# Pair products of a Taylor attention in square blocks, split between GpSimd and VectorE

## The diff under test

The 120 pairs are no longer made as 15 products, each of one feature by all that follow it, but as square blocks: one of 8x8, two of 4x4, four of 2x2, and the eight neighbours (0,1), (2,3), ... as one more. The order of the feature rows follows, and the table of forms is built from the same list. GpSimd makes the 8x8 block, VectorE the other seven products, at the head of its own rows. GpSimd's products with the denominators and its sum of two groups go in four pieces of 256 columns, and the sum comes after the third group's product. VectorE's statistics, layer norms, denominator spreads and table scalings move to other places of the same loop.

```diff
+CORNERS = [(i, w) for w in (8, 4, 2) for i in range(0, TD, 2 * w)]
+PAIRS_IJ = [(i + a, i + w + c) for i, w in CORNERS for a in range(w) for c in range(w)] + [(i, i + 1) for i in range(0, TD, 2)]
...
+        PIECE = SEQ // 4
...
             def normalise(b, n):
                 pool.wait_ge(spread, 2 * (b * (GROUPS - 1) + n) + 2)
-                g.tensor_tensor(yT[:, n, :], yT[:, n, :], den[:, :], ALU.mult).then_inc(y_group, 1)
-                if n == 1:
-                    pool.wait_ge(y_group, b * (GROUPS - 1) + 2)
-                    g.tensor_tensor(yT[:, 1, :], yT[:, 0, :], yT[:, 1, :], ALU.add).then_inc(y_pair, 1)
+                for c in range(0, SEQ, PIECE):
+                    last = g.tensor_tensor(yT[:, n, c:c + PIECE], yT[:, n, c:c + PIECE], den[:, c:c + PIECE], ALU.mult)
+                last.then_inc(y_group, 1)
+
+            def add_pair(b):
+                pool.wait_ge(y_group, b * (GROUPS - 1) + 2)
+                for c in range(0, SEQ, PIECE):
+                    last = g.tensor_tensor(yT[:, 1, c:c + PIECE], yT[:, 0, c:c + PIECE], yT[:, 1, c:c + PIECE], ALU.add)
+                last.then_inc(y_pair, 1)
...
                 k = krows[:, group].rearrange("p t h d -> p (t h) d")
-                o = ROW_PAIRS
-                for i in range(TD - 1):
-                    width = TD - 1 - i
-                    last = g.tensor_tensor(psi[:, :, o:o + width], k[:, :, i:i + 1].to_broadcast([P, PAST * GH, width]),
-                                           k[:, :, i + 1:TD], ALU.mult)
-                    o += width
-                last.then_inc(pairs_ready, 1)
+                i, w = CORNERS[0]
+                g.tensor_tensor(psi[:, :, 0:w * w].rearrange("p n (a c) -> p n a c", c=w),
+                                k[:, :, i:i + w].unsqueeze(3).to_broadcast([P, PAST * GH, w, w]),
+                                k[:, :, i + w:i + 2 * w].unsqueeze(2).to_broadcast([P, PAST * GH, w, w]), ALU.mult).then_inc(pairs_ready, 1)
...
                 normalise(b, 1)
                 normalise(b, 2)
+                add_pair(b)
...
             def project(b, last=None):
                 if last is not None:
-                    for t in range(TILES // 2, TILES):
-                        layer_norm(b, t)
                     for t in range(3):
                         normalise(last, t)
...
                     squares = psi[:, :, ROW_SQUARES:ROW_SQUARES + TD]
+                    for i, w in CORNERS[1:]:
+                        o = PAIRS_IJ.index((i, i + w))
+                        v.tensor_tensor(psi[:, :, o:o + w * w].rearrange("p n (a c) -> p n a c", c=w),
+                                        k[:, :, i:i + w].unsqueeze(3).to_broadcast([P, PAST * GH, w, w]),
+                                        k[:, :, i + w:i + 2 * w].unsqueeze(2).to_broadcast([P, PAST * GH, w, w]), ALU.mult)
+                    o = PAIRS_IJ.index((0, 1))
+                    v.tensor_tensor(psi[:, :, o:o + TD // 2], k[:, :, 0:TD:2], k[:, :, 1:TD:2], ALU.mult)
                     v.reduce_sum(ksum[:, :], k, AX).then_inc(ksum_ready, 1)
...
                     mask_diagonals(g, 0)
                     if g >= 1:
                         add_before(g - 1, 1)
-                    if following is not None and g == 0:
-                        for t in range(4):
+                    mask_diagonals(g, 1)
+                    if following is not None and g <= 1:
+                        for t in range(4 * g, 4 * g + 2):
                             tile_stats(following, t)
-                    mask_diagonals(g, 1)
+                    if following is not None and g >= 2:
+                        layer_norm(following, 2 * (g - 2))
+                        layer_norm(following, 2 * (g - 2) + 1)
                     if g >= 2:
                         spread_den(b, g - 2)
-                    if following is not None:
-                        if g == 0:
-                            for t in range(4, TILES):
-                                tile_stats(following, t)
-                        if g == 1:
-                            variances(following)
-                        if g % 2 and b >= len(later):
-                            scale_tables((b - len(later)) * 2 + g // 2)
                     mask_diagonals(g, 2)
+                    if following is not None and g <= 1:
+                        for t in range(4 * g + 2, 4 * g + 4):
+                            tile_stats(following, t)
+                    if following is not None and g == 1:
+                        variances(following)
                     if g >= 2:
                         keep_den(b, g - 2)
-                    if following is not None and g >= 2:
-                        for t in range(2):
-                            layer_norm(following, (g - 2) * 2 + t)
...
                     add_before(g, 0)
+                    if following is not None and g % 2 and b >= len(later):
+                        scale_tables((b - len(later)) * 2 + g // 2)
...
                 add_before(GROUPS - 1, 1)
+                if following is not None:
+                    for t in range(TILES // 2, TILES):
+                        layer_norm(following, t)
                 spread_den(b, GROUPS - 2)
```

More of the change, by code:

```diff
@@ L36 @@
 FORMS = P + VP
-PAIRS_IJ = [(i, j) for i in range(TD) for j in range(i + 1, TD)]
+CORNERS = [(i, w) for w in (8, 4, 2) for i in range(0, TD, 2 * w)]
+PAIRS_IJ = [(i + a, i + w + c) for i, w in CORNERS for a in range(w) for c in range(w)] + [(i, i + 1) for i in range(0, TD, 2)]
 ROW_PAIRS, ROW_SQUARES, ROW_LINEAR, ROW_ONE = 0, len(PAIRS_IJ), len(PAIRS_IJ) + TD, len(PAIRS_IJ) + 2 * TD
```

## The computation

```python
def taylor_feature_map(x):                      # FEATURE_DIM = 16, so IU, JU are 120 pairs i < j
    x2 = x[..., :, None] * x[..., None, :]
    off = x2[..., IU, JU]
    diag = jnp.square(x)
    ones = jnp.ones_like(x[..., :1])
    return jnp.concatenate([ones, x / RRD, diag / (RD * R2), off / RD], axis=-1)
...
kv = jnp.cumsum(k[..., None, :] * v[..., :, None], axis=2)
y = jnp.einsum('bhtD,bhtdD->bhtd', q, kv)
z = jnp.cumsum(k, axis=2)
denom = jnp.sum(q * z, axis=-1, keepdims=True) + EPS
y = y / denom
...
x = x + _L0_attn_ref(xn, ...) + _L0_ffn_ref(xn, ...)
```

## Where the time went without the edit

| | before |
|---|---|
| median of 3 runs | 3518.23 us (3514.08 to 3519.43) |
| profiled execution | 3512.02 us |
| its span | 3510.2 us |
| PE busy | 3342.0 us (95%) |
| DVE busy | 2764.8 us (79%) |
| ACT busy | 2516.7 us (72%) |
| POOL busy | 1559.5 us (44%) |
| mean granted clock of TensorE | 0.987 |

### One profiled run, no edit

How to read it: one execution, slowest core, us unless ns; L and a number is a source line. 1 busy time by engine, 2 the same in 40 slices (tenths; PEclk the granted TensorE clock), 3 DMA queues, 4 the chain that set the end, 5 groups by cost and what they waited for, 6 DMA issues and landing times.

```text
span 3510.2 us, 96771 instructions
## 1 busy us (share of the span) xinstructions
PE 3342.0 (95%) x36960; PEld 2503.0 (71%) x36960; DVE 2764.8 (79%) x8256; ACT 2516.7 (72%) x5629; POOL 1559.5 (44%) x1675
## 2 busy tenths in 40 slices
PE   7888888888699999999999999999999999999999
PEld 4444454545378878888788788887887888878877
DVE  4777777776688888788888888888888888888886
ACT  5567766667377777777777777777777777777775
POOL 4435544454334444444444444444444444444443
PEclk9999999999899999999999999999999999999999
DMA  6655766556322222222222222222222222222211
GB/s 161 146 127 117 159 150 139 107 101 132 109 67 65 66 72 62 71 66 62 73 66 67 71 61 72 67 63 71 64 68 71 61 72 66 63 71 66 68 47 42
DMA packets 289966, 293.95 MB, mean 84 GB/s; under 512 B 40960, under 2 KB 221536, under 8 KB 288992
## 3 DMA queue, kind: packets, MB, share of 16 engines
q1 hardware_dynamic: 289504, 287.74, 34.1%
HBM read 104.89 MB, written 58.73 MB: 47 GB/s over the span
## 4 chain that ended last, share of the span: by engine, by line
PE 73%; DVE 1%; ACT 0%; issue 0%; POOL 0%; DMA 0%; SPq 0%; DVEq 0%; POOLq 0%
PE f_ps L1567 19%; PE f_ps L1675 16%; PE f_ps L1687 9%; PE f_ps L1652 6%; PE f_ps L1631 4%; PE f_ps L1572 3%; PE f_ps L1594 3%; PE f_ps L1612 3%; PE f_ps L1641 2%; PE f_ps L1601 2%; PE f_ps L1680 2%; PE f_ps L1616 2%; PE f_ps L1659 1%; PE f_ps L1553 0%; ACT pr L1483 0%; PE f_ps L1554 0%
## 5 line engine op out<-in xcount | busy, mean ns | idle before, releaser
L1238 POOL TENSOR_TENSOR turned<-qk,rot 128x256 f32<-128x256 f32 x512 | 404.6, 811 | 1249.4 <-ACT qk L1450 1236.0
L1567 PE MATMUL f_ps<-wqkv_s,hT 128*128 128x512 f32 x1536 | 707.7, 596 | 8.8 <-DMA hT<-xnT_dram 5.5
L1675 PEld LDWEIGHTS f_ps<-hnT,w_s 128*128 128x128 f32 x5120 | 591.7, 192 | 63.0 <-issue 59.8
L1318 DVE CUSTOM_DVE_ANT_0 pr<-f_ps,masks_s 128x192 f32<-128x192 f32 x1024 | 326.4, 355 | 358.9 <-PE f_ps L1601 357.1
L1675 PE MATMUL f_ps<-hnT,w_s 128*128 128x128 f32 x5120 | 592.5, 275 | 2.5 <-DVE hnT L1375 2.5
L1483 ACT ACTIVATE pr<-pr,nmax,rnorm 128x192 f32<-128x192 f32 x1024 | 545.1, 535 | 43.9 <-DVE nmax L1325 43.9
L1567 PEld LDWEIGHTS f_ps<-wqkv_s,hT 128*128 128x128 f32 x1536 | 277.1, 191 | 273.7 <-issue 186.8
L1335 DVE TENSOR_SCALAR pr<-pr,rsum 128x192 f32<-128x192 f32 x1024 | 445.3, 496 | 9.0
L1687 PE MATMUL f_ps<-w_s,act_u 128*128 128x256 f32 x1536 | 352.7, 379 | 0.0
L679 ACT ACTIVATE weights<-t_ps,four_s 128x1024 f32<-128x1024 f32 x320 | 326.5, 1134 | 16.4 <-PE t_ps L835 16.3
L1245 POOL TENSOR_TENSOR rnorm<-ssq,f_mhalf 128x8 f32<-128x8 f32 x128 | 255.7, 1998 | 164.4 <-DVE ssq L1295 164.4
(11 more groups left out here) (150 smaller groups left out, 6798.8 us busy)
## 6 DMA issues: line engine op xcount, KB each, us to landing
vw<-vw SPq DMA_DIRECT2D x628, 128.0 KB, 2.5
qkT<-parts_dram SPq DMA_DIRECT2D x384, 128.0 KB, 5.7
kT<-kT SPq DMA_DIRECT2D x124, 256.0 KB, 2.7
parts_dram<-shared SPq DMA_DIRECT2D x64, 384.0 KB, 3.2
xnT_dram<-xnT SPq DMA_DIRECT2D x8, 1025.0 KB, 9.2
xs<-x_dram SPq DMA_DIRECT2D x8, 1024.0 KB, 8.4
xn_dram<-xn SPq DMA_DIRECT2D x8, 1024.0 KB, 5.3
attn_dram<-ao SPq DMA_DIRECT2D x8, 1024.0 KB, 10.2
```

The lines of the kernel that those rows point to most:

```text
L1238: g.tensor_tensor(turned[:, heads, f], qk[:, heads, z], sines, ALU.mult).then_inc(done, 1)
L1318: last = v.tensor_tensor_reduce(out=chances(h), in0=ps[:, SCORES[p], k * 256:k * 256 + BAND], in1=mask_of(it)[:, HALF - k * HALF:HALF - k ...
L1567: last = mm(ps[:, b, :], rows, wqkv_s[:, l, c, i * INNER:(i + 1) * INNER], start=(c == 0), stop=(c == KC - 1))
L1675: last = mm(ps[:, UP[j // 2], o:o + P], w1_s[:, l, c, half * FULL + j * P:half * FULL + j * P + P], hnT[:, c, :], start=(c == 0), stop=(c ...
```

## Timing with the edit

The edit hardly moved the run time (-0.44%).

| | before | after |
|---|---|---|
| median of 15 runs each | 3520.31 us (3511.73 to 3530.82) | 3505.25 us (3498.04 to 3511.41) |
| ratio after / before | | 0.9956, 95% interval 0.9946 to 0.9967 |
| span of the profiled execution | 3510.2 us | 3503.1 us |
| mean granted clock of TensorE | 0.987 | 0.987 |

A forecast was written before the change was run, and what follows sets the result against it. In the first part TensorE is busiest but waits for VectorE's masks, held by GpSimd. Per batch 9 - 1 - 4 - 3, about 1 us, 1.5 with relief; times eight, 12 us: 3506 us, range 3470 to 3545.

The forecast's parts named there:

- GpSimd's long products hold VectorE, and TensorE behind it: First part, last two groups of a batch: during a 1024-element GpSimd product VectorE finishes at most one operation; TensorE waits 2.84, 4.24 us.
- The 2.99 and 3.00 us: Times quoted for two layer-norm operations of VectorE held by GpSimd's products, against a median of 0.48 us.
- GpSimd's products in pieces of 256 columns: GpSimd's denominator products: 256-element pieces should let VectorE in between, removing nine us a batch except 1 us.
- the layer norms moved ahead of the denominators would save little: VectorE's layer norms ahead of the denominator: little saved, since TensorE waits only 0.46 us there.
- The wait of 0.46 us: TensorE's wait at the layer norms ahead of the denominator, given as the reason that moving them saves little.
- The won time: Per batch nine us removed: about 3 us between state products, about 6 us for the second wait and slower clock.
- one of residue: Of the nine us a batch removed by 256-element products, 1 us was left as still lost.
- The price of VectorE's pair rows: VectorE's seven pair blocks in each group: 2.1 us a group, perhaps half on the path, 4 us a batch.
- What work and collisions cost together: Added per batch: 4 us for VectorE's pair blocks and 3 us for collisions with GpSimd's largest block.
- The collision with the 8x8 block: GpSimd's 1024-element pair product (2.5 us) starts when VectorE must mask and keep the turned state: three collisions, 3 us a batch.
- The two terms: Removed per batch: 9 us less 1 of residue; added per batch: 4 us of VectorE work and 3 us of collisions.
- 4 us of relief at the batches' ends: Some relief at each batch's end, raising the gain from about 1 us to 1.5 us per batch.

## Looking back

### Why the time came out as predicted, and why not for the reasons given

The main cause of the outcome: 15 us are what is left of 40 to 45 us won and 28 us lost. Won by VectorE being held less behind GpSimd's 1024-column products and sum: with the new places alone (layer norms ahead of the step that sets GpSimd's product going, GpSimd's sum behind its last product), the pairs left on GpSimd and the products whole, the kernel took 3476.59 us against 3516.29. Lost by the split of the pairs: the changed kernel takes 3505.25 us, and 3476.76 us with the 120 pairs back on GpSimd.

- That GpSimd's long products hold VectorE, and TensorE behind it, was right. (The 2.99 and 3.00 us quoted for it are each two layer norms together, which take 0.88 us when nothing holds them.) TensorE's waits for the masks fell from 53.1 to 3.1 us in all. The Trainium skill, page "SBUF — State Buffer", section "SBUF: two separate sides", says that VectorE and GpSimd share a port pair as an exclusive lock, held for the whole instruction, which VectorE needs in certain modes or with two inputs in SBUF against a GpSimd operation that reads SBUF. The traces agree: in the changed kernel with whole products a mask beside GpSimd's product took 2.59 us (1.20 to 1.23 alone), while VectorE's copy out of PSUM beside the same product took its usual 0.32 us.
- The forecast gave the win to GpSimd's products in pieces of 256 columns, and said that the layer norms moved ahead of the denominators would save little. That step failed. In the changed kernel the pieces are worth nothing (whole products: 3500.58 us), nor are they beside the new places without the split (3476.59 us whole, 3476.76 us in pieces); on VectorE's old places, with only GpSimd's sum moved, they are worth 35 to 40 us (3502.94 to 3467.84 us). VectorE's new places are worth 26 us from the same start (3502.94 to 3476.59 us), and both together 26 as well (3476.76 us). Pieces and places cure the same collision, and the second cure adds nothing. (That it is the layer norms among VectorE's moves is argued from TensorE's waits for the masks, 37.5 us without the moves and 18.6 with them; the moves weren't run one by one.) The wait of 0.46 us that the forecast named is that for the layer norms at the batch's end. Those in the third and fourth group, which it had named as held, each stood right behind the operation that sets GpSimd going, and so were the first to be held; that moving them would free them it did not say. It also gave no part of the win to the sum's place, which alone is worth 13 us (3502.94 against 3516.29).
- The won time was put at nine us a batch less one of residue, 64 us in eight. It measured 40 to 45 us with the pairs left on GpSimd, and 53 with the pieces and the later sum alone. Much of the missing part is a wait that the forecast hadn't: the load of the fourth group's heads, issued by SyncE behind the first group's inverted denominators, became the last to arrive once the third group was shorter. TensorE's wait for it grew from 5.5 to 19.2 us with the pairs left on GpSimd and the products in pieces, and to 27.9 us in the changed kernel (with the products whole and the pairs left it was 8.8 us, but 18.6 us of waits for the masks stayed). In one batch of the changed kernel the clock was granted at 0.50 for 6.6 us behind 2.72 us of waiting. With half of that load issued ahead, the changed kernel took 3491.74 us, 13.5 us less.
- The price of VectorE's pair rows was right as work, 2.1 us a group forecast and 2.04 measured. What work and collisions cost together was put at seven us a batch, 56 us; it measured 28 (24 with the products whole). The collision with the 8x8 block is real (2.83 us for a mask instead of 1.2; six pair products in 3.15 us instead of 1.28), but the wait for the turned state grew by only 6.3 us in all, where three collisions at 1 us in each of eight batches would be 24. The forecast price also left out a place: TensorE's wait for VectorE's rows ahead of the first state product of a batch, 2.33 us in one batch looked at, with the granted clock at 0.52 in the product behind it. And it had no clock on the price side: of the 26 us between the profiled spans with and without the split, 10 are products that TensorE ran slower.
- The two terms were too large by about 20 and 28 us, in opposite directions, and the sum of 12 us, which holds 4 us of relief at the batches' ends (TensorE's wait for the layer norms there fell by 2.9 us), came out at 15. The number was right by that luck, not by the account.

### What to carry to other kernels

When an engine's long operation holds a neighbour, first look which of the neighbour's operations stands directly behind the one that releases it: moving it ahead, or cutting the long operation, each undid much of the same collision here (26 us, with the other moves beside it, and 35 us), and both together gave no more than one (26 us). A change with several parts wants each part run by itself: here two edits without the third were 37 us faster than the whole. Before counting a removed wait as won, look at what arrives next, such as a load queued behind another engine's result: its arrival is the new end of the stretch.

### What the runs showed of the hardware that was not expected

The clock did not follow the length of the wait before it. In the kernel after, 2.72 us of TensorE waiting in one batch were followed by 0.50, the lower of its two levels (1.2 GHz), for 6.6 us. In the kernel before, waits of 2.84 to 2.85 us for the same mask at the same place of six batches were followed by a value product of 1.07 to 1.10 us in four of them, and of 1.58 and 1.93 us in two. Two of the six, with a granted clock of 1.00 and of 0.50 behind the wait:

```profile
424.26 1.07 PE L851 MATMUL t_ps<-weights,vals 128*32 128x256 f32 x16 [2.84 <-DVE weights L458]
...
750.55 1.93 PE L851 MATMUL t_ps<-weights,vals 128*32 128x256 f32 x16 [2.85 <-DVE weights L458]
```

What tells them apart wasn't tried. So what a removed wait gives back in clock differs from batch to batch.

GpSimd's block of 8x8 pairs with both inputs broadcast took 1.95 us at the median for 1024 elements a partition, less than the 2.54 us of its plain product of two full tensors of that size. And its product in four pieces took longer than whole (4.63 against 2.54 us) where VectorE had masks to run in between, and 2.78 us at the batch's end, where VectorE ran nothing beside it.
